# A block with a scan mixer and a mixture of experts: the expert stage from split fp16 matmuls to fp32 matmuls, with the weights laid out beforehand

## The edit

The host lays out every weight as the matmuls want it: gate, up and down of all experts, the shared one too, stand in one array with the contracted index on the partitions, and x, the attention weights, the router and the condition are laid out beforehand too. The kernel loads the experts in eight chunks of four (12 KB in each partition) straight to where the matmuls read them. All transposes of weights on TensorE and all halves on ScalarE and VectorE are gone. The hidden rows are stored, gathered and transposed as fp32, and each product is one fp32 matmul for each 128 of the contraction: for a pair of tiles 4 fp32 matmuls for gate and up in the place of 12 fp16 ones, and 2 for down in the place of 6, all of 256 columns. The transposes of the gathered rows are 4 fp32 ones in the place of 8 fp16 ones. The loop over the mixer steps is written out. The store of the hidden rows now reads the buffer that the next batch's rows are written to, so GpSimd's add waits for that store and for TensorE's transposes. The expert stage waits for all chunks.

```diff
-        wgu = sb("wgu", [P, E + 1, C, 2, 2 * I], fp16)
-        wdn = sb("wdn", [P, E + 1, 2, D], fp16)
+        wall = sb("wall", [P, E + 1, WN], fp32)
+        wgu = wall[:, :, 0:C * 2 * I].rearrange("p e (c n) -> p e c n", c=C)
+        wdn = wall[:, :, C * 2 * I:WN]
...
-    hid_dram = nc.dram_tensor("hidden_dram", (T, HL), fp16, kind="Internal").ap()
+    hid_dram = nc.dram_tensor("hidden_dram", (T, D), fp32, kind="Internal").ap()
...
+        CHUNK = 4
+        CHUNKS = E // CHUNK
...
-            for s in range(3):
-                body(s)
-            with engine.Fori(3, B - 1) as s:
-                body(s)
-            for s in range(B - 1, B + 3):
+            for s in range(B + 3):
...
-            def load_pair(pair, slot):
-                e = ds(2 * pair, 2)
-                sp.dma_start(nat[:, slot, 0, :, :], gate_w[e, :, :].rearrange("e i d -> i e d"))\
-                  .then_inc(nat_ld[slot], 16)
-                sp.dma_start(nat[:, slot, 1, :, :], up_w[e, :, :].rearrange("e i d -> i e d"))\
-                  .then_inc(nat_ld[slot], 16)
-                for j in range(2):
-                    sp.dma_start(nat[:, slot, 2, j, :].rearrange("p (r i) -> p r i", i=I),
-                                 down_w[ds(2 * pair + j, 1), :, :].rearrange("e (r p) i -> p (e r) i", p=P))\
-                      .then_inc(nat_ld[slot], 16)
-            for h in range(2):
-                load_pair(h, h)
-            def next_first_pair(s):
-                sp.wait_ge(pair_ps, UNITS * s + 3)
-                load_pair(PPB * (s + 1), 0)
+            def load_experts(n):
+                last = E + 1 if n == CHUNKS - 1 else CHUNK * n + CHUNK
+                sp.dma_start(wall[:, CHUNK * n:last, :], w_all[:, CHUNK * n:last, :]).then_inc(ld_experts, 16)
+            load_experts(0)
...
                     load_rows(bc_b, s - 1, CB, bcb_ld)
                 if batch(s) and batch(s + 1):
-                    for h in range(1, PPB):
-                        sp.wait_ge(pair_ps, UNITS * s + 3 * h + 3)
-                        load_pair(PPB * (s + 1) + h, h)
+                    load_experts(s + 1)
                 if batch(s - 2):
-                    sp.wait_ge(h16lo_ok, s - 1)
-                    sp.dma_start(hid_t[:, ds(TPB * (s - 2), TPB), :], h16[:, :, :]).then_inc(hid_stored, 16)
+                    sp.wait_ge(h2_ok, s - 1)
+                    sp.dma_start(hid_t[:, ds(TPB * (s - 2), TPB), :], h2).then_inc(hid_stored, 16)
...
                     pool.wait_ge(bcb_ld, 16 * b + 16)
-                    at_least(pool, h16lo_ok, b)
-                    pool.tensor_tensor(h2, xh2, bc_b[:, 0:1, :].to_broadcast([P, TPB, D]), ALU.mult)\
+                    pool.tensor_tensor(xh2, xh2, bc_b[:, 0:1, :].to_broadcast([P, TPB, D]), ALU.mult)\
                         .then_inc(h2m_ok, 1)
                     pool.wait_ge(h2m_ok, b + 1)
-                    pool.tensor_tensor(h2, h2, bc_b[:, 1:2, :].to_broadcast([P, TPB, D]), ALU.add)\
+                    at_least(pool, hid_stored, 16 * b)
+                    at_least(pool, h2T_ps, b)
+                    pool.tensor_tensor(h2, xh2, bc_b[:, 1:2, :].to_broadcast([P, TPB, D]), ALU.add)\
                         .then_inc(h2_ok, 1)
-                    pool.wait_ge(h16hi_ok, b + 1)
-                    pool.tensor_tensor(h16[:, :, D:HL], h2, h16[:, :, 0:D], ALU.subtract).then_inc(h16lo_ok, 1)
...
-            def hi_half(s, u):
-                act.wait_ge(pair_ps, UNITS * s + u + 1)
-                w, j = pair_weights(s, u)
-                act.activation(w[:, :, 0, :], bank[5 + j][:, :].rearrange("p (c n) -> p c n", c=2),
-                               ACT.Copy, scale=SPLIT).then_inc(pair_hi, 1)
...
-                    act.wait_ge(h16T_ps, s - 2)
-                    act.activation(h16T[:, :, :, :].rearrange("p q c t -> p (q c t)"), bank16[3], ACT.Copy)\
-                       .then_inc(h16T_ok, 1)
-                if batch(s):
-                    hi_half(s, 2)
-                if batch(s - 2):
-                    at_least(act, hid_stored, 16 * (s - 2))
-                    act.wait_ge(h2_ok, s - 1)
-                    act.activation(h16[:, :, 0:D], h2, ACT.Copy).then_inc(h16hi_ok, 1)
+                    act.wait_ge(h2T_ps, s - 2)
+                    act.activation(h2T[:, :, :, :].rearrange("p q c t -> p (q c t)"), bank[3][:, :], ACT.Copy)\
+                       .then_inc(h2T_ok, 1)
...
-                        act.activation(hidT[:, slot, 0, :, :].rearrange("p g n -> p (g n)"),
-                                       bank[4 + slot][:, 0:G * P], ACT.Copy).then_inc(hidhi_ok, 1)
+                        act.activation(hidT[:, slot, :, :].rearrange("p g n -> p (g n)"),
+                                       bank[4 + slot][:, 0:G * P], ACT.Copy).then_inc(hidT_ok, 1)
...
-                                       bank16[slot], ACT.Copy).then_inc(xT_ok, 1)
+                                       bank[slot][:, :], ACT.Copy).then_inc(xT_ok, 1)
...
-            def lo_half(s, u):
-                dve.wait_ge(pair_hi, UNITS * s + u + 1)
-                w, j = pair_weights(s, u)
-                dve.scalar_tensor_tensor(w[:, :, 1, :], bank[5 + j][:, :].rearrange("p (c n) -> p c n", c=2),
-                                         SPLIT, w[:, :, 0, :], ALU.mult, ALU.subtract).then_inc(pair_lo, 1)
...
-                        dve.wait_ge(hidhi_ok, j + 1)
-                        dve.tensor_tensor(hidT[:, slot, 1, :, :].rearrange("p g n -> p (g n)"),
-                                          bank[4 + slot][:, 0:G * P],
-                                          hidT[:, slot, 0, :, :].rearrange("p g n -> p (g n)"),
-                                          ALU.subtract).then_inc(hidlo_ok, 1)
...
+            dve.wait_ge(hid_stored, 16 * B)
             hot_steps(hots)
...
-            def transposes(s, units):
-                for u in units:
-                    h, j = u // 3, u % 3
-                    pe.wait_ge(nat_ld[h], 64 * s + 64)
-                    if isinstance(s, int) and s == 0 and u == 0:
-                        pe.wait_ge(w_lo, 3)
-                    at_least(pe, pair_lo, UNITS * s + u - 2)
-                    if j < 2:
-                        for c in range(C):
-                            for m in range(2):
-                                ins = pe.transpose(bank[5 + j][:, (2 * c + m) * P:(2 * c + m + 1) * P],
-                                                   nat[:, h, m, j, c * P:(c + 1) * P], ident[:, :])
-                    else:
-                        for e in range(2):
-                            for r in range(C):
-                                ins = pe.transpose(bank[7][:, e * D + r * P:e * D + (r + 1) * P],
-                                                   nat[:, h, 2, e, r * I:(r + 1) * I], ident[:, :])
-                    ins.then_inc(pair_ps, 1)
...
+            pe.wait_ge(ld_experts, 16 * CHUNKS)
...
-                            for n in range(2 * C):
-                                m = g * 2 * C + n
-                                ins = pe.transpose(bank16[slot][:, m * P:(m + 1) * P],
-                                                   xg[:, place, g, n * P:(n + 1) * P], ident16[:, :])
+                            for c in range(C):
+                                m = g * C + c
+                                ins = pe.transpose(bank[slot][:, m * P:(m + 1) * P],
+                                                   xg[:, place, g, c * P:(c + 1) * P], ident[:, :])
                         ins.then_inc(xT_ps, 1)
                     if (now := pair(i, q, 4)) is not None:
                         j, slot, place, body = now
-                        pe.wait_ge(hidlo_ok, j + 1)
+                        pe.wait_ge(hidT_ok, j + 1)
+                        if shared(i, j - 2):
+                            pe.wait_ge(shy_ok, j - 2 - RT // G + 1)
+                        else:
+                            at_least(pe, y_ok, j - 1)
                         for g in range(G):
-                            w = wdn[:, ds(expert[G * q + g], 1), :, :].rearrange("p a h d -> p (a h) d")
-                            for n, (a, m) in enumerate(PARTS):
-                                ins = pe.matmul(bank[6 + slot][:, g * D:(g + 1) * D], hidT[:, slot, a, g, :],
-                                                w[:, m, :], start=(n == 0), stop=(n == 2))
+                            w = wdn[:, ds(expert[G * q + g], 1), :].rearrange("p a d -> p (a d)")
+                            ins = pe.matmul(bank[6 + slot][:, g * D:(g + 1) * D], hidT[:, slot, g, :], w,
+                                            start=True, stop=True)
                         ins.then_inc(y_ps, 1)
                     if (now := pair(i, q, 3)) is not None:
                         j, slot, place, body = now
...
                         pe.wait_ge(xT_ok, j + 1)
                         for g in range(G):
-                            w = wgu[:, ds(expert[U + G * (q - 1) + g], 1), :, :, :]\
```

(131 more changed lines are left out.)

150 lines of the change are left out of this document (28 added, 122 removed).

## The program it belongs to

```python
mod = (silu(c) @ wmod).reshape(8, 6, 1, 256)      # sa, ca, ga, sb, cb, gb; ga, gb kept off zero
h = layernorm(x) * (1 + ca) + sa
# mixer: d = sigmoid(decay); projected = h @ W_in.T
# state_t = d * state_{t-1} + (1 - d) * projected_t ; y = state @ W_out.T + bias
x = x + ga * mixer(h)
h = layernorm(x) * (1 + cb) + sb
flat = h.reshape(-1, 256)                         # 2048 x 256
scores = sqrt(softplus(flat @ router_w.T))
idx = top_k(scores + expert_bias, 4)              # probs: scores of the 4, normalised
def swiglu(x, wg, wu, wd):                        # 256 -> 128 -> 256
    g, u = clip(x @ wg.T, -7, 7), clip(x @ wu.T, -7, 7)
    return (silu(g) * u) @ wd.T
out = sum_e probs[:, e] * swiglu(flat, gate_w[e], up_w[e], down_w[e]) + swiglu(flat, shared...)
x = x + gb * out
```

## Baseline

| | before |
|---|---|
| median time | 405.58 us |
| profiled execution (span) | 403.4 us |
| PE, DVE, ACT, POOL busy in the span | 254.7, 281.5, 186.1, 210.3 us |
| mixer, 60 to 125 us: PE, DVE, ACT, POOL busy of 65 | 39.4, 55.3, 44.1, 26.5 us |
| routing, 125 to 155 us: PE, DVE busy of 30 | 16.0, 24.0 us |
| experts, 180 to 305 us: PE, DVE, ACT, POOL busy of 125 | 114.3, 85.0, 70.3, 78.5 us |
| granted TensorE clock, 60 to 125 and 180 to 305 us | 0.86, 0.97 |
| sum, 320 to 403 us: PE, DVE, POOL busy of 83 | 6.5, 46.0, 57.7 us |
| VectorE low halves in the mixer (L849, all forms) | 48 of some 0.68 us |
| ScalarE high halves in the mixer (L576, all forms) | 48 of some 0.59 us |

### One profiled run, no edit

The page is one execution under the profiler, slowest core; times in us unless marked ns, Lnnn a source line. Parts: engine busy times, 40 slices in busy tenths (PEclk is TensorE's granted clock), DMA queues, the critical chain, the costliest instruction groups (busy, mean ns, idle before and its releaser), DMA issues.

```text
span 403.4 us, 8119 instructions
## 1 busy us (share of the span) xinstructions
PE 254.7 (63%) x2223; PEld 211.8 (52%) x2224; DVE 281.5 (70%) x655; ACT 186.1 (46%) x333; POOL 210.3 (52%) x253
## 2 busy tenths in 40 slices
PE   1875977878313656899999999985799930000000
PEld 0474966767212535788898888874588820000000
DVE  2797798988778875667777777754567978544444
ACT  4053666677590624556666656652356521111110
POOL 1002444555400038888888777865000777777771
PEclk9969899999756555999999999999899975555555
DMA  6936698897240003556666666689955334444442
GB/s 235 361 105 189 203 245 233 237 248 197 68 130 0 1 13 93 157 170 201 191 200 182 199 185 186 188 116 118 173 171 171 93 98 137 143 126 128 125 130 65
DMA packets 53158, 62.61 MB, mean 155 GB/s; under 512 B 5722, under 2 KB 46732, under 8 KB 53140
## 3 DMA queue, kind: packets, MB, share of 16 engines
q1 hardware_dynamic: 44976, 39.78, 32.3%
q0 software_dynamic: 7680, 20.98, 22.9%
q10 hardware_dynamic: 484, 1.63, 1.1%
HBM read 45.55 MB, written 16.82 MB: 155 GB/s over the span
## 4 chain that ended last, share of the span: by engine, by line
PE 26%; DMA 11%; POOL 11%; issue 5%; DVE 4%; ACT 1%; DVEq 0%; ACTq 0%; SPq 0%; POOLq 0%
PE bank L1316 13%; POOL wgu L535 11%; DMA expert_out_dram<-mix_room 7%; PE bank L1298 6%; PE bank L1288 5%; DMA wgu<-expert_out_dram,slot_of 3%; PE bank L1306 2%; DVE wgu L1076 2%; DMA nat<-hidden_dram,col 1%; DVE mix_room L1023 1%; ACT wgu L694 1%; DVE wgu L1079 1%; DVE mix_room L1046 0%; DVEq L1076 0%; POOL nat L520 0%
## 5 line engine op out<-in xcount | busy, mean ns | idle before, releaser
L520 POOL DMA_INDIRECT nat<-hidden_dram,col x96 | 95.0, 989 | 23.9 <-issue 22.1
L535 POOL DMA_INDIRECT wgu<-expert_out_dram,slot_of x64 | 63.8, 997 | 50.7 <-DMA expert_out_dram<-mix_room 31.5
L1316 PE MATMUL bank<-wgu,bc 128*128 x672 | 86.8, 281 | 0.0
L1316 PEld LDWEIGHTS bank<-wgu,bc 128*128 128x128 f16 x672 | 67.8, 101 | 8.8
L677 ACT ACTIVATE bc<-bank 128x1024 f16<-128x1024 f16 x56 | 57.0, 1018 | 10.7 <-PE bank L1288 10.7
L1298 PE MATMUL bank<-wdn,wmod_s 128*128 x336 | 46.9, 276 | 10.0 <-DVE wmod_s L1038 9.9
L1046 DVE TENSOR_SCALAR mix_room<-bank 128x512 f32<-128x512 f32 x56 | 38.7, 691 | 14.8 <-PE bank L1316 11.1
L683 ACT ACTIVATE mix_room<-mix_room 128x256 f32<-128x256 f32 x56 | 23.3, 417 | 54.7 <-DVE mix_room L1046 54.0
L1288 PE MATMUL bank<-ident,nat 128*128 128x128 f16 x448 | 36.0, 226 | 13.4 <-DMA nat<-hidden_dram,col 9.2
L1076 DVE SCALAR_TENSOR_TENSOR wgu<-wgu,weight 128x256 f32<-128x256 f32 x48 | 23.3, 486 | 29.3 <-ACT wgu L694 24.0
L1023 DVE COPY mix_room<-bank 128x512 f32<-128x512 f32 x48 | 32.9, 685 | 12.9 <-DMA expert_out_dram<-mix_room 11.2
(11 more groups left out here) (174 smaller groups left out, 439.5 us busy)
## 6 DMA issues: line engine op xcount, KB each, us to landing
expert_out_dram<-mix_room SPq DMA_DIRECT2D x48, 256.0 KB
nat<-in_L_ffn_gate_w_dram SPq DMA_DIRECT2D x16, 256.0 KB, 4.0
nat<-in_L_ffn_up_w_dram SPq DMA_DIRECT2D x16, 256.0 KB, 4.1
nat<-in_L_ffn_down_w_dram SPq DMA_DIRECT2D x32, 128.0 KB, 4.3
xs<-in_L_attn_x_dram SPq DMA_DIRECT2D x4, 512.0 KB, 11.2
bc<-mod_rows_dram SPq DMA_DIRECT2D x16, 128.0 KB, 4.2
bc<-mod_rows_dram SPq DMA_DIRECT2D x8, 256.0 KB, 5.4
hidden_dram<-h SPq DMA_DIRECT2D x8, 256.0 KB, 5.0
```

Source lines behind the costliest of these rows:

```text
L520: pool.indirect_dma_start(xg[:, place, g, :], None, hid_dram, bass.IndirectOffsetOnAxis(ap=col[:, place, g:g + 1], axis=0))\
L535: pool.indirect_dma_start(yg[:, t % CU, k, :], None, y_dram, bass.IndirectOffsetOnAxis(ap=slot_of[:, t, k:k + 1], axis=0))\
L1316: ins = pe.matmul(bank[2 + slot][:, g * 2 * I:(g + 1) * 2 * I], xT[:, slot, g, a * C + c, :], w[:, c, m, :], start=(n == 0), stop=(n == 3 ...
```

## A guess before measuring

The prediction took the expert stage as bound by TensorE and the mixer's step by GpSimd's loop of row load, multiply and add. Sum: 405.6 + 33 (expert stage) - 8 (mixer) = 430 us, between 415 and 442.

## Measured

The edit cost 2.7% of the run time.

The changed kernel takes 415.77 us (median of four executions, 413.87 to 417.22), the kernel before in the same comparison 404.63 us. The ratio is 1.0266, with a 95% interval from 1.0214 to 1.0318. The profiled execution of the changed kernel has a span of 411.7 us against 403.4 us.

The account below looks back on a forecast made before the run.

Parts of the forecast that it names:

- 33 us for the expert stage: Expert stage: the loss entered in the sum, from an estimate of 31 to 36 us for slower fp32 matmuls.
- An fp32 product of 256 columns: Expert stage matmuls: one fp32 product costs about 0.44 us, in the place of three fp16 ones at 0.33 us.
- 56 pairs lose 31 to 36 us: Expert stage: 56 pairs of tiles each lose about 0.65 us of TensorE time, 36 us at most.
- that work is mostly beside the limit: Mixer: work removed from TensorE, ScalarE and VectorE hardly shortens steps; GpSimd's loop stays, 0 to 8 us won there.
- 8.6 us: Mixer: step between GpSimd's adds over seven steps, of which row load, multiply and add make 8 us.
- The rival of the prediction: Mixer: VectorE set the step, which falls to 5 us, giving back 38 us: 401 us; faster had chance 0.09.
- the new wait: Mixer: GpSimd's add also waits for the hidden rows' store, behind a chunk of experts in its queue; no size given.
- 8 us won in and around the mixer: Mixer: 0 to 8 us won in the steps, 2 before them, 2 to 3 behind; 8 us in all.

## Review

### Why the prediction had the direction and more than twice the size

The prediction said 430 us (415 to 442), slower with a chance of 0.87. The kernel became slower, 415.77 us against 404.63, by 11 us where 24 had been forecast; the time lies at the lower edge of the range.

**The main cause of the slowdown is the fp32 matmuls of the expert stage, and a new wait in the mixer weighs as much.** The matmuls lengthen a pair of tiles from 2.77 to 3.25 us, while TensorE bounds that stage. With only these matmuls put back to fp16 (other operands, the same counts and sizes) the changed kernel took 396.33 us, 19.4 us less. The wait, of GpSimd's add for the store of the hidden rows, took back what the lighter mixer had won: with only that store issued ahead of the chunk of experts, the changed kernel took 396.67 us, 19.1 us less. With only one of the two the kernel is 1.5 to 1.7% faster than the kernel before; with both it is 2.7% slower. So the direction was partly luck: the forecast had 33 us for the expert stage, which lost 10.5, and nothing for the wait, and without the wait the kernel would have become faster.

**Right: what bounds the stage, and nearly the price of one product.** An fp32 product of 256 columns was taken as 0.44 us from the mixer's records and is 1.73/4 = 0.43 us; three fp16 ones are 0.33 us. The way there had some luck: 0.50 us was scaled by a clock of 0.88, but over the time of those records (26 to 97 us) the granted clock was 0.96, which gives 0.48 us. The row transposes stay at 0.44 us a pair. The Trainium skill, page "FP8 and Floating Point Precision", section "TensorE Precision Notes", says that true FP32 takes four passes through the array. The trace agrees: 0.433 us is 3.97 times the 0.109 us of an fp16 product of the same 256 columns, at a granted clock of 1.00 (the higher level, 2.4 GHz) in both.

**Mis-sized: "56 pairs lose 31 to 36 us", the first wrong step.** Three things make 10.5 us of it. First, a pair loses 0.48 us and not 0.55 to 0.65: the kernel before took 2.77 us a pair and not 2.64, by the issue gap of about 0.35 us every fourth pair and the slower transposes behind it, and both are gone in the changed kernel. The matmuls themselves were priced nearly right: put back to fp16 alone, they make a pair 0.63 us shorter (3.25 to 2.62 us), 29.6 us over 47 intervals; some 7 us of that the change gave back with the gap. Second, the multiplication took all 56 pairs at the steady rate. The results of the last routed pair come out before the last shared pairs are done, and there are 47 intervals between the first and the last of the 48 stores of results. With the slow gathers of empty slots removed from both kernels, this stage takes 152.6 us against 130.8, 21.8 us more, near 47 x 0.475 = 22.3; the kernels take 416.44 against 394.5 us, 21.9 us apart. That is what the change costs this stage when nothing covers it up. Third, and most: the prediction read the steady stretch and took it for the stage. From 262 to 289 us the kernel before was not bound by TensorE. 14 tiles without tokens gathered one row 128 times over, the gathers filled the DMA engines (share 0.92 at 130 GB/s), stores of results took 6 to 9 us and VectorE waited for them; then the clock fell, and twelve matmuls took 2.53 and not 1.31 us. Letting empty slots gather other rows shortened the kernel before from 403.1 to 394.5 us and its stage by 12.4 us, and did nothing for the changed kernel (416.44 us), though its gathers from 283 to 300 us landed in 3.6 and not 7.2 us. A slower TensorE had hidden them. So the change paid 21.8 us and was spared about 11 us that the kernel before had been losing anyway.

**Wrong: "that work is mostly beside the limit", on the mixer.** The step of the kernel before was read as 8.6 us from seven steps of a filling pipeline, the first two of which are quick (5.7 and 4.6 us); in steady state it is 9.8 us. The row load, multiply and add alone, 8 us, were taken as the limit. They are not what set 9.8 us: without the transposes and halves of the weights, and with the store of the hidden rows issued ahead of the chunk of experts, a step takes 7.65 us and GpSimd's last add starts at 87.2 in the place of 103.3 us. So the removed work was worth about 2 us a step, and 4.7 us before the steps. The rival of the prediction, 401 us by a short mixer, comes near the 396.67 us of that kernel in its number only: its step was to fall to 5 us and not 7.65, and it too counted 33 us for the matmuls.

**Foreseen, but without a price: the new wait.** The prediction named the add's wait for a store behind a chunk in the same queue. It still forecast 8 us won in and around the mixer; the expert stage started only 0.8 us earlier, at 151.8 against 152.6 us. With the store issued ahead of the chunk it started at 134.5 us. The store landed 8.7 us after its issue, so the adds came 11.2 us apart; issued before the chunk it landed in 5.0 us (7.65 us a step, kernel 396.67 us), and with two buffers the add did not wait (8.1 us a step, kernel 398.98 us), though the store still took 8.7 us. Either takes 17 to 19 us off. By the Trainium skill, page "DMA: Bandwidth & Descriptors", section "Queues, rings and completion order", a completion's semaphore increment lands only after every earlier write from the same DMA engine. That fits the 8.7 us, nearly those of the chunk (8.5 us) issued just ahead, though these runs cannot tell this rule from plain waiting for the ring. TensorE's granted clock in the mixer fell too, from 0.98 to 0.81 (30 to 103 us), and the products of L995 took 22.7 us where they had taken 16.0. It is not what made the long step: with the store issued ahead the clock there is 0.83, and the step 7.65 us.

In sum, profiled executions: +21.8 us for the expert stage without the stall (some +29 for the fp32 matmuls, some -7 with the gap), -11.4 us for the stall that no longer shows (12.4 before, 1.0 after), -0.8 us up to the start of the expert stage (-4.7 for the earlier mixer start, +4.9 for its longer steps, -1.0 between its last add and the expert stage), -1.4 us behind it: 8.2 us of the 8.3 between the spans. How the 9.8 us step of the kernel before divides between TensorE, ScalarE and VectorE was not tried. Why reads of one row by all partitions are slow, in the memory or on the way, stays open.

### What to carry to other kernels

- Before multiplying a saving per iteration by the number of iterations, look at the busy time in stretches of the whole stage. A stretch in which the bounding engine is idle (21.85 of 30 us here) does not pay the saving or the loss, and padding work, such as empty tiles that all gather one row, is a likely place.
- When a change deletes work beside a chain, measure the loop's step in its steady state, from one instruction of successive iterations, and price every new wait the change adds. A store whose completion gates a loop belongs ahead of a large load in its queue.

### What the runs showed of the hardware that was not expected

- An indirect gather in which all 128 partitions fetch the same 1 KB row took 7.2 us to land (median), against 3.6 us with 128 different rows in the same stretch of the same kernel, and beside such gathers single 256 KB stores of results took 6 to 9 us. With different rows the slowest of them took 4.6 us in that kernel, and the median 2.8 us.
- Exchanging two DMA issues in one queue, 256 KB ahead of 1.5 MB and not behind it, took the small one from 8.7 to 5.0 us and the large one only from 8.5 to 8.9 us.
